# The turned copy of s by an HBM round trip and VectorE instead of TensorE transposes, with a new order of a turn

## The diff under test

Step t's s leaves SBUF by a DMA of ScalarE to an HBM scratch, and comes back by four DMAs of SyncE, each onto 32 partitions, in an order that lets VectorE's block transpose write the turned s. The eight TensorE transposes and the copy from PSUM are gone. The third convolution comes first in a turn and writes to `out_ps`, its activation writes into `s_all`, and the sum is formed there. The Gram matrix of a step is done half in the turn two later and half in the turn three later. Ten output groups, not six, stand ahead of inverse two, and 19 between its pieces.

```diff
-EARLY = 6
+EARLY = 10
+AMID = 19
...
+            def fetch_s(t):
+                sp.wait_ge(s_sent[t % 2], 16 * (t // 2 + 1))
+                wait(sp, s_transposed, t)
+                for i in range(QUADS):
+                    sp.dma_start(s_quads[i * SIDE:(i + 1) * SIDE].rearrange("p c k n -> p (c k) n"),
+                                   s_moved[t, :, i].rearrange("(g k) n -> k g n", k=SIDE)
+                                   ).then_inc(s_placed, 16)
...
-            for t in range(1, T):
+            for t in range(1, X_SLOTS):
                 load_x(t)
-            for j in range(STORES):
+            for t in range(T - 1):
+                fetch_s(t)
+                if t + X_SLOTS < T:
+                    load_x(t + X_SLOTS)
+            for j in range(EARLY // CT - 3):
+                store(j)
+            fetch_s(T - 1)
+            for j in range(EARLY // CT - 3, STORES):
                 store(j)
...
             def conv2(t):
                 pe.wait_ge(o1_ready, t + 1)
-                if t + 1 < T:
-                    pe.wait_ge(r_ready, t + 2)
+                wait(pe, o2_ready, t)
+                if t == T - 1:
+                    pe.wait_ge(out_evac["act"], 3)
...
-            def turn_s(t):                      # TensorE
-                pe.wait_ge(s_ready, t + 1)
-                wait(pe, s_evac, t)
...
-                for q in range(PER_HALF):
-                    mm = nc.tensor.transpose(out_ps[:, q // 4, (q % 4) * P:(q % 4 + 1) * P],
-                                             s_all[:, t, q * P:(q + 1) * P], ident[:])
...
# TensorE, a turn
+                if last is not None:
+                    conv2(last)
+                place(0)
                 conv0(turn)
+                place(1)
...
+                if older is not None:
+                    gram_of(older, range(4, 6))
                 place(2)
+                if older is not None:
+                    gram_of(older, range(6, 8))
                 place(3)
...
+                conv1(turn)
+                place(4)
...
+                    gram_of(old, range(0, 4))
                 place(5)
...
# ScalarE
+            def send_s(t):
+                act.wait_ge(s_ready, t + 1)
+                act.dma_start(s_moved[t].rearrange("p i n -> p (i n)"), s_all[:, t]).then_inc(s_sent[t % 2], 16)
...
# VectorE
+            def turn_s(t):
+                dve.wait_ge(s_placed, 16 * QUADS * (t + 1))
+                wait(dve, gram_done, HALVES * (t - 1))
+                nc.vector.transpose(
+                    turned[:, t % 2, :, C:GW].rearrange("p (c m) (k b) -> p m c k b", c=HALVES, b=SIDE),
+                    s_quads[:].rearrange("p c k (m a) -> p m c k a", a=SIDE)).then_inc(s_transposed, 1)
...
+                # a turn: turn_x(last, 0), turn_x(last, 1), turn_s(old), add_s(last), turn_x(last, 2), turn_x(last, 3)
```

More of the change, by code:

```diff
@@ L61, in projection_kernel @@
     OWN = GROUPS // B
-    INVERSE_TURN = STEPS + 2
+    INVERSE_TURN, INVERSE_PLACE = STEPS + 2, 4
+    BLOCKS_OF_S = K // SIDE
     assert J == CT * SPACED
@@ L85, in projection_kernel @@
         turned = sb("turned", [P, 2, CHUNKS, GW])
+        s_quads = sb("s_quads", [P, HALVES, BLOCKS_OF_S, HALF])
+        s_moved = nc.dram_tensor("s_moved", [T, P, QUADS, HALF], F32, kind="Internal").ap()
         r = sb("r", [P, 2, COLS])
         o1 = sb("o1", [P, COLS])
-        o2 = sb("o2", [P, COLS])
         s_all = sb("s_all", [P, T, COLS])
@@ L133, in projection_kernel @@
         s_ready = sem("s_ready")
-        s_turned = sem("s_turned")
-        s_evac = sem("s_evac")
+        s_transposed = sem("s_transposed")
+        s_sent = [sem(f"s_sent{i}") for i in range(2)]
+        s_placed = sem("s_placed")
         xt_ready = sem("xt_ready")
@@ L164, in inverse_at @@
         def inverse_at(turn, place):
-            n = (turn - INVERSE_TURN) * PER_TURN + place
+            n = (turn - INVERSE_TURN) * PER_TURN + place - INVERSE_PLACE
             return n if 0 <= n < len(INVERSE) else None
@@ L185, in pair_of @@
         def pair_of(n):
-            return (0, 0, 1, 1, 1, 2)[n] if n < EARLY else n % PAIRS
+            return (0, 2, 0)[n] if n < 3 else (n + 1) % PAIRS
         def group_before(n):
             return max((m for m in range(n) if pair_of(m) == pair_of(n)), default=None)
-        assert inverse_at(T - 1, 0) is None
+        assert inverse_at(T - 1, 0) == len(INVERSE) - 1
         @block.sync
@@ L236, in _, with root_rows @@
                                     ).then_inc(root_ready, 1)
-            for b in range(B):
+            def root_rows(b):
                 pool.wait_ge(rows_summed, b + 1)
@@ L240, in _ @@
                                         ).then_inc(rows_rooted, 1)
+            for b in range(B):
+                root_rows(b)
         @block.tensor
@@ L247, in conv0 @@
                 wait(pe, o1_ready, t)
-                wait(pe, o2_ready, t - 1)
                 for k in range(SPACED):
@@ L272, in conv2 @@
                 pe.wait_ge(o1_ready, t + 1)
-                if t + 1 < T:
-                    pe.wait_ge(r_ready, t + 2)
+                wait(pe, o2_ready, t)
+                if t == T - 1:
+                    pe.wait_ge(out_evac["act"], 3)
                 for h, c in ((0, 0), (1, 1), (0, 1), (1, 0)):
                     own = slice(h * K, (h + 1) * K)
-                    mm = nc.tensor.matmul(conv_ps[c * K:(c + 1) * K, 2 + h, :], w12[own, 1],
+                    mm = nc.tensor.matmul(out_ps[c * K:(c + 1) * K, h, :], w12[own, 1],
                                           o1[own, c * CH:(c + 1) * CH], start=True, stop=True)
                 mm.then_inc(conv2_done, 1)
-            def turn_s(t):
-                pe.wait_ge(s_ready, t + 1)
-                wait(pe, s_evac, t)
-                if t == T - 2:
-                    pe.wait_ge(out_evac["act"], 2)
-                for q in range(PER_HALF):
-                    mm = nc.tensor.transpose(out_ps[:, q // 4, (q % 4) * P:(q % 4 + 1) * P],
-                                             s_all[:, t, q * P:(q + 1) * P], ident[:])
-                mm.then_inc(s_turned, 1)
             def gram_of(t, qs):
@@ L293, in gram_of @@
                 if qs[0] == 0:
-                    pe.wait_ge(s_evac, t + 1)
+                    pe.wait_ge(s_transposed, t + 1)
                     pe.wait_ge(xt_ready, PIECES * t + PIECES // 2)
@@ L301, in gram_of @@
                     for c in range(HALVES):
+                        m = c * PER_HALF + q
                         mm = nc.tensor.matmul(gram_ps[c * K:(c + 1) * K, 0:GW],
-                                              turned[:, t % 2, c * PER_HALF + q, C:GW],
-                                              turned[:, t % 2, c * PER_HALF + q, :],
+                                              turned[:, t % 2, m, C:GW], turned[:, t % 2, m, :],
                                               start=(first and q == 0), stop=(last and q == PER_HALF - 1))
-                if qs[-1] == PER_HALF - 1:
+                if qs[-1] in (PER_HALF // 2 - 1, PER_HALF - 1):
                     mm.then_inc(gram_done, 1)
@@ L340, in output @@
                 if j % (HALVES * STEPS) == 0 and ct == 0:
+                    pe.wait_ge(s_ready, STEPS * (b + 1))
                     pe.wait_ge(proj_ready, HALVES * (b + 1))
-                if group_before(n) is None:
-                    pe.wait_ge(*((s_evac, T - 2), (o1_ready, T), (o2_ready, T))[pair_of(n)])
+                if n in (0, 5):
+                    pe.wait_ge(o2_ready, T - 1 + (n == 5))
+                elif n == 1:
+                    pe.wait_ge(r_ready, T)
+                elif n == 3:
+                    pe.wait_ge(o1_ready, T)
                 else:
                     pe.wait_ge(out_evac[taken_by(group_before(n))], taken_until(group_before(n)))
-                if n == EARLY:
-                    pe.wait_ge(s_evac, T)
                 pair = bank_pair(n)
-                by_quad = s_all[:, first:first + HALVES].rearrange("p h (m i a) -> p i h m a", i=QUADS, a=SIDE)
+                by_quad = s_all[:, first:first + HALVES].rearrange("p h (i n) -> p i h n", i=QUADS)
                 for c in range(HALVES):
@@ L359, in _ @@
             for turn in range(T):
-                last, old = step_at(turn, 1), step_at(turn, 2)
+                last, old, older = step_at(turn, 1), step_at(turn, 2), step_at(turn, 3)
                 def place(p):
@@ L364, in place @@
                         inverse(0, inverse_at(turn, p))
+                if last is not None:
+                    conv2(last)
+                place(0)
                 conv0(turn)
-                place(0)
+                place(1)
                 if turn == T - 1:
                     output(0)
[L370 to L374, removed]
-                place(2)
[L376 to L380, removed]
+                if older is not None:
+                    gram_of(older, range(4, 6))
+                place(2)
+                if older is not None:
```

(89 more changed lines are left out.)

## The computation

```python
residual = _bn_lrelu(_conv1x1(x, w0, b0), g0, be0, m0, v0)      # x: (16, 256, 128, 128), K = 64
out = _bn_lrelu(_conv1x1(residual, w1, b1), g1, be1, m1, v1)
out = _bn_lrelu(_conv1x1(out, w2, b2), g2, be2, m2, v2)
sub = out + residual                                            # "s" in the kernel
Vt = sub.reshape(b_, K, hw)
Vt = Vt / (L1_EPS + jnp.sum(jnp.abs(Vt), axis=2, keepdims=True))
mat = jnp.einsum('bkn,bjn->bkj', Vt, Vt)
mat_inv = jnp.linalg.inv(mat)
proj = jnp.einsum('bkj,bjn->bkn', mat_inv, Vt)
pf = jnp.einsum('bkn,bcn->bkc', proj, xf)
out = jnp.einsum('bkn,bkc->bcn', Vt, pf)                        # (16, 256, 128, 128)
```

## The kernel as it stood

| | before |
|---|---|
| timed, median of 3 (lowest to highest) | 314.02 us (313.28 to 315.68) |
| profiled execution, span of the slowest core | 313.9 us |
| PE, DVE, ACT busy | 265.5, 159.5, 123.9 us |
| HBM read, written | 33.89, 33.55 MB |
| queue q1 (x loads and stores) | 67.12 MB, 62.9% of 16 engines' span |
| first and last third convolution's activation | 27.9 and 208.2 us |
| SyncE's x loads issued, stores issued | 0.7 to 181 us, 205 to 308 us |

### One profiled run, no edit

How to read it: one execution, slowest core, us unless ns; L and a number is a source line. 1 busy time by engine, 2 the same in 40 slices (tenths; PEclk the granted TensorE clock), 3 DMA queues, 4 the chain that set the end, 5 groups by cost and what they waited for, 6 DMA issues and landing times.

```text
span 313.9 us, 7483 instructions; the slowest of 8 cores (304.6 to 313.9 us)
## 1 busy us (share of the span) xinstructions
PE 265.5 (85%) x3372; PEld 137.3 (44%) x3372; DVE 159.5 (51%) x235; ACT 123.9 (39%) x130; POOL 2.7 (1%) x10
## 2 busy tenths in 40 slices
PE   0455988999999699999998999999999988766660
PEld 0333563654664436557556475344333333222220
DVE  0441771746754707587887667564333313534341
ACT  1035242444245033443432424563376665323331
POOL 1000000000000000000000000000000000000000
PEclk9999997999999879999999999999999997999996
DMA  6999196355575470707437070033499997999997
GB/s 144 322 309 317 32 252 154 130 179 197 165 248 146 147 269 2 268 4 269 132 140 267 13 262 2 2 137 134 167 388 354 346 346 274 389 356 354 356 356 329
DMA packets 22543, 67.92 MB, mean 216 GB/s; under 512 B 1776, under 2 KB 1904, under 8 KB 18416
## 3 DMA queue, kind: packets, MB, share of 16 engines
q1 hardware_dynamic: 22016, 67.12, 62.9%
q10 hardware_dynamic: 496, 0.34, 0.4%
HBM read 33.89 MB, written 33.55 MB: 215 GB/s over the span
## 4 chain that ended last, share of the span: by engine, by line
PE 66%; DMA 20%; DVE 5%; issue 3%; SPq 2%; ACT 2%; DVEq 0%; ACTq 0%
PE gram_ps L302 24%; PE conv_ps L256 17%; DMA out_steps<-out_s 16%; PE conv_ps L277 5%; PE out_ps L287 5%; DMA xs<-x_steps 5%; PE conv_ps L353 5%; PE conv_ps L267 4%; PE out_ps L353 2%; DVE out_s L529 2%; SPq L200 2%; PE inv_ps L322 1%; DVE turned L509 1%; ACT out_s L454 1%; PE inv_ps L315 0%
## 5 line engine op out<-in xcount | busy, mean ns | idle before, releaser
L302 PE MATMUL gram_ps<-turned 128*64 128x320 f32 x512 | 80.4, 451 | 2.1 <-issue 2.1
L256 PE MATMUL conv_ps<-xs,w0T 32*64 32x256 f32 x2048 | 63.6, 389 | 18.2 <-DMA w0T<-w_t 11.9
L509 DVE STREAM_TRANSPOSE turned<-xs 128x1024 f32<-128x1024 f32 x64 | 75.1, 1216 | 3.8 <-DMA xs<-x_steps 3.7
L256 PEld LDWEIGHTS conv_ps<-xs,w0T 32*64 32x64 f32 x2048 | 47.4, 136 | 29.9 <-issue 20.1
L353 PE MATMUL conv_ps<-s_all,proj 64*128 64x512 f32 x168 | 45.8, 637 | 10.5 <-ACT out_s L454 8.9
L302 PEld LDWEIGHTS gram_ps<-turned 128*64 128x64 f32 x512 | 36.3, 140 | 38.6 <-issue 17.6
L426 ACT ACTIVATE r<-conv_ps,bn_bias,bn_scale 128x1024 f32<-128x1024 f32 x16 | 19.3, 1206 | 79.5 <-PE conv_ps L256 79.5
L454 ACT ACTIVATE out_s<-conv_ps 128x1024 f32<-128x1024 f32 x32 | 32.4, 1023 | 33.7 <-DMA out_steps<-out_s 22.6
L516 DVE TENSOR_TENSOR s_all<-r,o 128x1024 f32<-128x1024 f32 x16 | 19.5, 1219 | 44.0 <-ACT o L440 44.0
L440 ACT ACTIVATE o<-conv_ps,bn_bias,bn_scale 128x1024 f32<-128x1024 f32 x16 | 19.3, 1205 | 41.0 <-PE conv_ps L277 41.0
L520 DVE COPY turned<-out_ps 128x1024 f32<-128x1024 f32 x16 | 19.6, 1225 | 22.5 <-PE out_ps L287 22.5
(11 more groups left out here) (62 smaller groups left out, 99.6 us busy)
## 6 DMA issues: line engine op xcount, KB each, us to landing
xs<-x_steps SPq DMA_DIRECT2D x64, 512.0 KB, 7.0
out_steps<-out_s SPq DMA_DIRECT2D x32, 1024.0 KB, 6.8
w0T<-w_t ACTq DMA_DIRECT2D x4, 64.0 KB, 8.0
w<-w_t ACTq DMA_DIRECT2D x2, 32.0 KB, 7.2
vecs<-vec_cols ACTq DMA_DIRECT2D x1, 7.5 KB, 6.6
```

What stands on the lines that cost most here:

```text
L256: mm = nc.tensor.matmul(conv_ps[c * K:(c + 1) * K, i, 0:HALF], w0T[own, k, ct], xs[own, t % X_SLOTS, ct, k, c * HALF:(c + 1) * HALF], star ...
L302: mm = nc.tensor.matmul(gram_ps[c * K:(c + 1) * K, 0:GW], turned[:, t % 2, c * PER_HALF + q, C:GW], turned[:, t % 2, c * PER_HALF + q, :], ...
L509: nc.vector.transpose(turned[:, t % 2, own, 0:C].rearrange("p m (j b) -> p m j b", b=SIDE), xs[:, t % X_SLOTS].rearrange("p ct k (m a) -> ...
```

## Forecast, written ahead of the run

The prediction took TensorE, without idle time, to bound the turns, and the stores to set the end from about 205 us. Saving 7 us in the turns and 2 us in the tail gave 314 - 7 - 2 = 305 us, range 297 to 316.

## On the chip

Run time went up by 9.6%.

The changed kernel took 343.45 us in the median of 4 runs (341.46 to 349.62), the kernel before 313.65 us (310.69 to 315.68). The ratio is 1.096, with a 95% interval of 1.084 to 1.109: slower by some 30 us, where 9 us faster was forecast. In the profiled execution the span went from 313.9 to 339.7 us. In some executions of any kernel here the cores of one die, or of both, show a lower granted clock and take some per cent longer (on the chips of the experiments the kernel before took up to 350 us so); the ratios leave such executions out.

What follows compares the result with a forecast made beforehand.

Steps and rivals of the forecast that it cites:

- The 1.02 us a turn of TensorE's transposes: In the turns: eight transposes leave TensorE, at most 14 us over 14 full turns; 0.5 us a turn taken, 7 us.
- VectorE's work hardly changes: In the turns: VectorE gives up a copy of 1.23 us for a transpose of about the same size, so no gain.
- the length of the trip: In each turn: send and fetch of s, each 1.5 us of transfer and 2 to 2.5 us of latency, 7.5 to 8 us.
- the ring of send, fetch, transpose and sum: From turn to turn: s summed, sent, fetched, turned, then the next sum; 10.2 to 10.8 us against 10.1 us of TensorE work.
- DMA busy 9 us of a turn: In the turns after the change: DMA is busy about 9 us of a turn, so sends meet x loads.
- The way to slower: In the turns: trip 10 us under x loads, turn 12.4 us, inverse pieces held, about 325 us; slower by over 1% 0.14.
- 2 us from four more output groups: In the tail: 2 MB of stores fill 6 us of idle DMA time, last s travels behind stores; 2 us net.

## Review

### Why the prediction was wrong

**The main cause.** The change puts a chain of two dependent transfers, s to HBM and back, where TensorE's transposes stood, and in a turn more than TensorE's work waits for it. With the same bytes and instructions, but the fetch reading other data so that it need not wait for the send, VectorE's last sum of s, the end of the turns, started at 197.3 us instead of 224.6 us (median of 8 cores), and cores 4 to 7 spanned 303.9 to 309.3 us instead of 329.0 to 339.2 us. The kernel before had 203.0 us for the same event.

The traffic alone is the smaller part: with send and fetch added to the kernel before, but the fetch not waiting for the send, that event moved from 203.0 to 216.2 us.

**The wait acts on two paths of about the same length.** One is VectorE's: send, fetch, transpose, sum, and then only the next send, 12.4 us and more, where TensorE had 11.15 us of work before and 1 us less now. The other is the order on SyncE: the x load of step t+3 stands behind the wait for step t's send, 83.8 us of waiting between 40 and 200 us. With the sum put ahead of the transpose on VectorE, which opens the first, the time was still 337.9 us, and TensorE's wait for x rose from 9.2 to 20.8 us. With send and fetch added to the kernel before, where nothing uses them, the time was 344.4 us with 30.3 us of waiting for x; without the wait for the send that was 1.2 us, and the last sum came at 216.2 instead of 232.7 us. How the loss in the changed kernel splits between the two is not settled: each hides the other. With the fetch issued by GpSimd or ScalarE instead, the x loads are no longer held, but with VectorE's order unchanged they start between the send and the fetch. A quarter of the fetch landed in 5.8 to 7.6 us (median) instead of 3.2 us, and the kernels took 359 to 401 us. The clock adds a part that was not measured by itself: from 60 to 120 us it was 0.91 on the slowest core of the changed kernel, whose TensorE now had gaps, and 1.00 on a core of the kernel before.

**What held.** The 1.02 us a turn of TensorE's transposes, which the prediction hoped to win, was a real price. With the wait for the send gone, TensorE's turn on its busiest core, core 3, was 95.01 - 84.30 = 10.7 us, 0.4 us of it waiting for x, against 11.15 us. The reading that VectorE's work hardly changes held as well: its new transpose takes 1.24 us, the copy took 1.23 us.

**The step that failed: the length of the trip.** The prediction put s to HBM and back at 7.5 to 8 us, from 1.5 us of transfer and 2 to 2.5 us of latency each way, and the ring of send, fetch, transpose and sum at 10.2 to 10.8 us, so that TensorE would still nearly set the turn. (Those terms add up to 7 to 8 us and, with the 2.4 us of VectorE, to 9.4 to 10.4 us; and x loads that land in 7.0 us where their transfer is 6.0 us leave 1 us of latency, not 2.) On the slowest core of the changed kernel four trips in a row took 13.6, 10.8, 10.0 and 12.1 us; the shortest was a send of 5.3 us, then 4.7 us from the fetch's first issue to its landing. Turns were (230.3 - 25.0) / 15 = 13.7 us there, against (209.4 - 29.1) / 15 = 12.0 us on the slowest core before. Latency was not what was off: where the send was issued 2.3 us ahead of the x load it took 2.6 to 3.3 us, less than the 3.5 to 4 us assumed for a leg. The Trainium skill ("DMA: Bandwidth & Descriptors", section "Latency and other measured facts") speaks of a fixed cost of about 2 us for a DMA, and of a smaller one where HBM is less loaded; by the 2 us and 1.5 us of transfer a leg would be 3.5 us, an estimate. The sends of 2.6 to 3.3 us lie just below it, and every send of the four trips above it, 4.0 to 7.2 us. The prediction took each transfer as if it had the DMA engines to itself, although the same text had DMA busy 9 us of a turn. A send of 512 KB took 5.8 us in the median and competed with 2 MB of x; and the last of the fetch's four DMAs is issued 1.3 us behind the first on SyncE (1.8 us in one turn), for which there was no term.

**What the sum left out: the order on SyncE, and the traffic.** The fetch waits for the send, and the x loads come after it in program order. Before, a load issued at 63.5 us was for the convolution at 79.8 us, 16.3 us ahead; now one issued at 76.5 us was for that at 87.8 us, 11.3 us ahead, which waited 0.2 us for it; other convolutions waited up to 4.2 us. No term stood for that, and none for what the added bytes cost by themselves: 203.0 us less 14 turns of 1.02 us is 189 us, an estimate, and without the wait for the send the last sum came at 197.3 us.

**The way to slower was the right one.** The prediction named it as the strongest: a trip of 10 us under the x loads, a turn of 12.4 us and 325 us. It had the mechanism of the first path, and 12.4 us was the shortest turn of that chain. It had a chance of 0.14 and missed the held x loads and the longer trips, so that the time lay 18 us above it.

**The stores.** The prediction counted on 2 us from four more output groups ahead of the inverse of image two. From the last sum to the end it was 109.6 us instead of 104.9 us (medians of 8 cores), so 4.7 us were lost. The stretch from 230 to 260 us moved 241 GB/s, no better than 234 GB/s from 210 to 240 us before, as VectorE waited 7.0 us for the last s. That trip is not ruled out as the reason: where the fetch didn't wait for the send it was 109.7 us on cores 4 to 7, as long, but VectorE waited 5.5 to 6.4 us for the last fetch there too (cores 4, 6 and 7). The other candidate is the order of the output groups. In the changed kernel the last eight pieces of that inverse have no output group between them, and stores run dry behind them; before, the same place was milder (core 0 after, then core 3 before; us, busy us of PE, PEld, DVE, ACT, POOL, then clock, DMA share, GB/s):

```profile
280.30:288.80 8.50, 8.33 (x32) 3.71 (x34) 2.67 (x4) 3.77 (x4) 0.00 (x0) 0.81 0.41 169
```

```profile
262.00:268.00 6.00, 6.00 (x26) 2.57 (x24) 2.45 (x2) 2.05 (x2) 0.00 (x0) 0.79 0.69 264
```

The DMA share is 0.41 for 8.5 us, against 0.69 for 6 us. Neither candidate was tried by itself, so the cause of these 4.7 us stays open.

### What to carry to other kernels

A round trip through HBM costs its latency wherever its end is waited for: draw the ring it closes over the turns, and price each leg with the queues as full as the rest of the turn makes them. An engine that issues both a dependent transfer and the prefetches behind it makes the prefetches wait too; and if the prefetch is put first, the dependent transfer pays, as the quarter of a fetch did with 5.8 to 7.6 us instead of 3.2 us. Opening one of two rings of like length shows little, so look for the next wait before a theory is dropped.

### What the runs showed of the hardware that was not expected

- A quarter of the fetch, 128 KB, landed in 3.2 to 4.2 us (medians of three kernels) when SyncE issued it behind the wait for the send and ahead of the x loads. From the same queue and in the same place, but with no wait for the send, it took 6.0 us, and 9.3 us in the kernel before with the traffic added. Issued by GpSimd or ScalarE beside 2 MB of x loads of another queue it took 5.8 to 7.6 us. One and the same queue gave 3.2 to 9.3 us, so the queue alone doesn't set it.
- The send of 512 KB took 5.8 us in the changed kernel, and 3.0 and 2.8 us where GpSimd or ScalarE issued the fetch and the x load started 2.3 us behind the send. With the sum put ahead of the transpose in the same two kernels it was 6.4 and 6.1 us again.
- The mean granted clock over the cores was 0.98 before, 0.95 after and 0.87 in the slowest kernel, the one whose fetch ScalarE issued. Its stretches stood partly at 2.4 and partly at 1.2 GHz (0.50 from 98 to 102 us on core 0), and TensorE had more gaps ahead of it; but beside it the kernel before also took 335 us, with clocks of 0.83 to 0.91 on some cores, so how much is the kernel's is open.
- With the DMA engines busy for 0.95 to 1.01 of the time, at 282 to 300 GB/s, and no wait for the send, TensorE was busy 59.5 of 60 us on one core and 55.0 to 58.3 us on the other seven. Before, at a DMA share of 0.53 to 0.59, it was 60.0 us on seven cores and 57.1 us on one, and in the changed kernel 47.8 us on the slowest core. So TensorE runs nearly full beside full DMA engines.
